# A graph kernel's first 16 index columns loaded by their own transfer, and a stored neutral row for nodes without edges

**Profile.** How to read it: one execution, slowest core, us unless ns; L and a number is a source line. 1 busy time by engine, 2 the same in 40 slices (tenths; PEclk the granted TensorE clock), 3 DMA queues, 4 the chain that set the end, 5 groups by cost and what they waited for, 6 DMA issues and landing times. The chain is left out here.

```text
span 4221.7 us, 41999 instructions
## 1 busy us (share of the span) xinstructions
PE 2259.9 (54%) x6940; PEld 1190.5 (28%) x6940; DVE 2710.8 (64%) x4198; ACT 1723.8 (41%) x1957; POOL 3159.9 (75%) x3324
## 2 busy tenths in 40 slices
PE   3777777777767776766623333333333333333345
PEld 1344444343433443433611111111111111111123
DVE  5555455545554544445547777877787777877896
ACT  2222222222222222222225555655565555655572
POOL 7777777777777777777777777777777777777775
PEclk8665676666666666555556665666666666666566
DMA  5445455544454454454134444444544444444452
GB/s 173 159 150 181 155 173 165 173 165 149 159 178 149 151 176 159 149 167 142 50 93 160 148 162 170 161 159 150 169 170 160 145 165 169 160 157 153 162 179 85
DMA packets 194922, 654.37 MB, mean 155 GB/s; under 512 B 72994, under 2 KB 78169, under 8 KB 180188
## 3 DMA queue, kind: packets, MB, share of 16 engines
q10 hardware_dynamic: 69641, 476.37, 30.2%
q0 software_dynamic: 106080, 162.38, 15.6%
q1 hardware_dynamic: 18931, 12.95, 1.0%
HBM read 379.26 MB, written 272.16 MB: 154 GB/s over the span
## 5 line engine op out<-in xcount | busy, mean ns | idle before, releaser
L970 POOL DMA_INDIRECT fetched<-tab,sources x1575 | 1490.0, 946 | 480.6 <-issue 480.6
L412 POOL DMA_INDIRECT h_src<-h_tab,sources x1566 | 1490.7, 952 | 477.9 <-issue 470.0
L1270 PE MATMUL zb_ps<-fetched,ident 128*128 128x496 f32 (+7 forms) x440 | 408.0, 1018 | 1026.3 <-DMA fetched<-tab,sources 1026.3
L446 PE MATMUL hw<-w_twice,soft 128*128 128x128 f32 x1612 | 522.6, 423 | 525.4 <-DVE msg L644 521.8
L619 DVE TENSOR_SCALAR zc<-z,b1h 128x512 f32<-128x512 f32 x248 | 161.4, 651 | 851.4 <-PE z L431 845.2
L446 PEld LDWEIGHTS hw<-w_twice,soft 128*128 128x128 f32 x1612 | 379.2, 291 | 896.7 <-issue 863.8
L516 ACT ACTIVATE lg<-zc 128x512 f32<-128x512 f32 x248 | 136.7, 551 | 1170.2 <-DVE zc L619 1029.2
L1135 DVE TENSOR_TENSOR_SCAN units<-mask,zb_ps 128x512 f32<-128x512 f32 (+7 forms) x220 | 255.6, 1162 | 403.2 <-PE zb_ps L1270 387.6
L448 PE MATMUL hw<-w_twice,edge 128*128 128x128 f32 x1612 | 467.3, 389 | 0.0
L1012 ACT ACTIVATE wt<-wt 128x496 f32<-128x496 f32 (+7 forms) x220 | 131.4, 597 | 767.2 <-DVE wt L1138 762.4
L1263 PE MATMUL zb_ps<-units,ident 128*128 128x496 f32 (+7 forms) x440 | 312.3, 803 | 243.1 <-DVE pw_ps L1139 237.3
(11 more groups left out here) (231 smaller groups left out, 3388.3 us busy)
## 6 DMA issues: line engine op xcount, KB each, us to landing
rbf<-in_rbf_t ACTq DMA_DIRECT2D x61, 1664.0 KB
s<-rows ACTq DMA_DIRECT2D x48, 1984.0 KB, 7.0
h_src<-h_tab SPq DMA_DIRECT2D x3840, 0.2 KB
fetched<-tab SPq DMA_DIRECT2D x3712, 0.5 KB
edge<-in_ef_t ACTq DMA_DIRECT2D x61, 832.0 KB, 7.9
s<-rows ACTq DMA_DIRECT2D x61, 832.0 KB, 4.5
v<-zeros ACTq DMA_DIRECT2D x61, 832.0 KB, 9.7
vin<-v ACTq DMA_DIRECT2D x48, 992.0 KB
```

The source lines that it names most:

```text
L412: nc.gpsimd.indirect_dma_start(g[k % 2][:, t, :], None, d.h1_tab, bass.IndirectOffsetOnAxis(m.sources[:, edge_at:edge_at + 1], 0)).then_in ...
L446: nc.tensor.matmul(out[:, at:at + P], soft[k % 2][:, col:col + P], m.w2_twice[:, :], start=(r == 0), stop=False, skip_group_check=True)
L970: nc.gpsimd.indirect_dma_start(g[k % G2][:, t, :], None, d.tab2, bass.IndirectOffsetOnAxis(m.sources[:, edge_at:edge_at + 1], 0)).then_inc ...
L1270: nc.tensor.matmul(out[:, :, 1:], m.ident[:, :], g[k % G2][:, 0:SIZES2[k], c].rearrange("p t c -> p c t"), start=False, stop=True, skip_gr ...
```

**Old kernel.**

- median of 3 runs: 4213.47 us (4213.18 to 4214.17)
- profiled execution: 4223.74 us, its span 4221.7 us
- busy: GpSimd (POOL), VectorE (DVE), TensorE (PE), ScalarE (ACT): 3159.9, 2710.8, 2259.9, 1723.8 us
- first gather waits for `sources`: 7.2 us, in one wait
- `sources`, 806 KB, issue to landing: 8.0 us
- `w_twice`, 16 KB, issue to landing: 2.2 us
- multiplication by `has` in the node phase: 5 of 0.48 to 0.96 us
- multiplication by `has` at the end: 8 of 0.22 to 0.69 us

**Task.**

```python
h = maximum(_layernorm(x), 0)
# layer 1
m = h[src] * (softplus_b05(rbf @ W1 + b1) @ W2 + b2) + (edge_f @ W3 + b3)
x = x + segment_sum(m, dst)
h = maximum(_layernorm(x), 0)
# layer 2
ef = concatenate([h[src], h[dst]])
att = relu(ef @ W_lin.T + b_lin)
ex = exp(att - segment_max(att, dst)[dst])
alpha = ex / segment_sum(ex, dst)[dst]
x = x + segment_sum(alpha * ef, dst) @ W_out.T + b_out
```

**Modification.** The first 16 columns of `sources` get a transfer and a semaphore of their own, ahead of everything else on ScalarE's queue, and the raw gathers wait for that one alone; the gathers of the sum phase wait for the rest. `s1` and `s2` get one more row, which SyncE fills at the start of the sum phase from a new tile `none` (ones in the denominator half and zeros in the numerator half for `s2`, zeros for `s1`). `last_i` of a node without edges points at that row, which costs one more VectorE operation on 128x49 elements. The multiplications by `has` in the node phase and at the end are gone, and the semaphores of the two groups of node gathers are shared.

```diff
--- before.py
+++ after.py
@@ -86,6 +86,11 @@
     return [b0 <= b < b1 for b0, b1 in sections].index(True)
 
 
+def agg1_arrivals(n):
+
+    return SECTIONS[n][1] - SECTIONS[n][0] if n < len(SECTIONS) else 0
+
+
 class Chain:
 
 
@@ -207,15 +212,16 @@
             nc.gpsimd.iota(m.early.turn_i[:, :, :], [[1, WB], [NB, P]], base=0, channel_multiplier=0).then_inc(s.iota_ready, 1)
             nc.gpsimd.iota(m.early.table_row_i[:, :], [[1, RC]], base=0, channel_multiplier=RC).then_inc(s.iota_ready, 1)
             nc.gpsimd.iota(m.early.row_base_i[:, :], [[1, 1]], base=-1, channel_multiplier=T).then_inc(s.iota_ready, 1)
-            pool.wait_ge(s.sources_in, 16)
+            pool.wait_ge(s.raw_sources_in, 16)
             for t in range(RAW):
                 nc.gpsimd.indirect_dma_start(m.early.raw[:, t, :], None, d.x,
                                              bass.IndirectOffsetOnAxis(m.sources[:, t:t + 1], 0)).then_inc(s.raw_in, 16)
 
         @block.scalar
         def _(act):
+            act.dma_start(m.sources[:, 0:RAW], d.src_rows[:, 0:RAW]).then_inc(s.raw_sources_in, 16)
+            act.dma_start(m.sources[:, RAW:T], d.src_rows[:, RAW:T]).then_inc(s.sources_in, 16)
             act.dma_start(m.w1_raw[:, :], d.W1).then_inc(s.w_in, 16)
-            act.dma_start(m.sources[:, :], d.src_rows).then_inc(s.sources_in, 16)
             act.dma_start(m.row_at1[:, :], d.src_fetched1).then_inc(s.row_at_in, 16)
             act.dma_start(m.row_at2[:, :], d.src_fetched2).then_inc(s.row_at_in, 16)
             for h in range(2):
@@ -241,6 +247,8 @@
             nc.vector.memset(m.w2_twice[:, :], 0.0).then_inc(s.w23_zero, 1)
             nc.vector.memset(m.w3_twice[:, :], 0.0).then_inc(s.w23_zero, 1)
             nc.vector.memset(m.early.table_i[0:1, 0, :], 0).then_inc(s.table_zero, 1)
+            nc.vector.memset(m.none[:, 0:C], 1.0).then_inc(s.none_set, 1)
+            nc.vector.memset(m.none[:, C:2 * C], 0.0).then_inc(s.none_set, 1)
 
             def centre(n):
                 b0, b1 = SETUP_SECTIONS[n]
@@ -385,12 +393,15 @@
         run_of = lambda k: by_channel(run, k)
         mask_of = lambda k: by_channel(mask[k % 2], k, C // 4)
         block = ctx.enter_context(nc.Block(no_gpsimd_drain=True))
-        s1_rows = d.s1.rearrange("(p t) c -> p t c", t=T)
+        s1_rows = d.s1[0:EDGES_PAD, :].rearrange("(p t) c -> p t c", t=T)
         v_rows = d.v.rearrange("(p t) c -> p (t c)", t=T)
 
         @block.sync
         def _(sp):
             table = d.dst_rows.rearrange("(p c) w -> p c w", c=RC)
+            sp.wait_ge(s.none_set, 2)
+            sp.dma_start(d.s1[EDGES_PAD:EDGES_PAD + 1, :], m.none[:, C:2 * C]).then_inc(s.none_stored, 16)
+            sp.dma_start(d.s2[EDGES_PAD:EDGES_PAD + 1, :], m.none[:, :]).then_inc(s.none_stored, 16)
             sp.wait_ge(s.table_zero, 1)
             sp.dma_start(m.early.table_i[:, 1:, :], table).then_inc(s.table_in, 16)
             sp.dma_start(m.early.table_i[1:RP, 0, :], table[0:RP - 1, RC - 1, :]).then_inc(s.table_in, 16)
@@ -404,6 +415,7 @@
 
         @block.gpsimd
         def _(pool):
+            pool.wait_ge(s.sources_in, 16)
             for k in range(CHUNKS):
                 for t in range(0 if k else RAW, SIZES[k] - (k in FETCHED1)):
                     if k >= 2 and t % GROUP == 0:
@@ -412,6 +424,7 @@
                     nc.gpsimd.indirect_dma_start(g[k % 2][:, t, :], None, d.h1_tab,
                                                  bass.IndirectOffsetOnAxis(m.sources[:, edge_at:edge_at + 1], 0)).then_inc(s.gather1_in[k % 2][t // (2 * GROUP)], 16)
             pool.wait_ge(s.indices_ready, 1)
+            pool.wait_ge(s.none_stored, 32)
             pool.wait_ge(s.rows1_stored, 16 * CHUNKS)
             for b in range(EARLY):
                 nc.gpsimd.indirect_dma_start(m.agg_early[:, b, :], None, d.s1,
@@ -604,7 +617,8 @@
                 dve.wait_ge(s.cnt_ready, TURNS)
                 dve.wait_ge(s.start_in, 16)
                 ch.then_wait(nc.vector.tensor_tensor(m.has[:, :], m.cnt[:, :], m.start[:, :], ALU.is_gt))
-                ch.then_wait(nc.vector.tensor_scalar(m.tmp[:, :], m.cnt[:, :], -1.0, 0.0, ALU.add, ALU.max))
+                ch.then_wait(nc.vector.scalar_tensor_tensor(m.tmp[:, :], m.cnt[:, :], float(-1 - EDGES_PAD), m.has[:, :], ALU.add, ALU.mult))
+                ch.then_wait(nc.vector.tensor_scalar(m.tmp[:, :], m.tmp[:, :], float(EDGES_PAD), None, ALU.add))
                 ch.then_wait(nc.vector.tensor_copy(m.last_i[:, :], m.tmp[:, :]))
 
                 ch.then_wait(nc.vector.scalar_tensor_tensor(m.tmp[:, :], m.start[:, :], float(-SKIP), m.has[:, :], ALU.add, ALU.mult))
@@ -842,7 +856,6 @@
                 part = slice(b0, b1)
                 dve.wait_ge(s.agg_in[n], 16 * (b1 - b0))
                 own = agg[:, b0 - EARLY:b1 - EARLY, :] if n else m.agg_early[:, :, :]
-                ch.then_wait(nc.vector.tensor_tensor(own, own, over_last(m.has[:, part]), ALU.mult))
                 ch.then_wait(nc.vector.tensor_tensor(m.x[:, part, :], m.x[:, part, :], own, ALU.add))
                 variance(nc, ch, s.var2_ready, m.x[:, part, :], xc[:, part, :], h2[:, part, :], stat[:, b0:b1], stat[:, NB + b0:NB + b1])
 
@@ -937,7 +950,7 @@
         nft = [wt[q][0:C + 1, :] for q in range(2)]
         turn, prod = pw, mask_ps
         block = ctx.enter_context(nc.Block(no_gpsimd_drain=True))
-        s2_rows = d.s2.rearrange("(p t) c -> p t c", t=T)
+        s2_rows = d.s2[0:EDGES_PAD, :].rearrange("(p t) c -> p t c", t=T)
         v_rows = d.v.rearrange("(p t) c -> p t c", t=T)
         maxima_rows = d.maxima.rearrange("(p t) c -> p t c", t=T)
 
@@ -978,7 +991,7 @@
             for n, (b0, b1) in enumerate(END_SECTIONS):
                 for b in range(b0, b1):
                     nc.gpsimd.indirect_dma_start(agg[:, b, :], None, d.s2,
-                                                 bass.IndirectOffsetOnAxis(m.last_i[:, b:b + 1], 0)).then_inc(s.agg2_in[n], 16)
+                                                 bass.IndirectOffsetOnAxis(m.last_i[:, b:b + 1], 0)).then_inc(s.agg_in[n], 16)
 
         @block.scalar
         def _(act):
@@ -1226,9 +1239,8 @@
             def divide(n):
                 b0, b1 = END_SECTIONS[n]
                 own = agg[:, b0:b1, :]
-                dve.wait_ge(s.agg2_in[n], 16 * (b1 - b0))
+                dve.wait_ge(s.agg_in[n], 16 * (agg1_arrivals(n) + b1 - b0))
                 ch.then_wait(nc.vector.reciprocal(own[:, :, 0:C], own[:, :, 0:C]))
-                ch.then_wait(nc.vector.tensor_tensor(own[:, :, 0:C], own[:, :, 0:C], over_last(m.has[:, b0:b1]), ALU.mult))
                 nc.vector.tensor_tensor(nf[:, b0:b1, :], own[:, :, C:2 * C], own[:, :, 0:C], ALU.mult).then_inc(s.nf_ready, 1)
 
             def results(n):
@@ -1424,6 +1436,9 @@
         self.w23_zero = sem("w23_zero")
         self.sources_in = sem("sources_in")
         self.raw_in = sem("raw_in")
+        self.raw_sources_in = sem("raw_sources_in")
+        self.none_set = sem("none_set")
+        self.none_stored = sem("none_stored")
         self.raw_var = sem("raw_var")
         self.raw_std = sem("raw_std")
         self.row_at_in = sem("row_at_in")
@@ -1444,9 +1459,8 @@
         self.gather2_in = [sem(f"gather2_in{q}") for q in range(G2)]
         self.found_ready = [sem(f"found_ready{q}") for q in range(2)]
 
-        self.agg2_in = [sem(f"agg2_in{n}") for n in range(len(END_SECTIONS))]
         self.x_in = [sem(f"x_in{n}") for n in range(len(SETUP_SECTIONS))]
-        self.agg_in = [sem(f"agg_in{n}") for n in range(len(SECTIONS))]
+        self.agg_in = [sem(f"agg_in{n}") for n in range(max(len(SECTIONS), len(END_SECTIONS)))]
 
 
 class Dram:
@@ -1474,11 +1488,11 @@
         self.out = out
         self.h1_tab = nc.dram_tensor("h1_tab", [NODES_PAD, C], fp32).ap()
         self.cnt_tab = nc.dram_tensor("cnt_tab", [NODES_PAD + 1, 1], fp32).ap()
-        self.s1 = nc.dram_tensor("s1", [EDGES_PAD, C], fp32).ap()
+        self.s1 = nc.dram_tensor("s1", [EDGES_PAD + 1, C], fp32).ap()
         self.v = nc.dram_tensor("v", [EDGES_PAD, C], fp32).ap()
         self.tab2 = nc.dram_tensor("tab2", [NODES_PAD, 2 * C], fp32).ap()
         self.maxima = nc.dram_tensor("maxima", [EDGES_PAD, C], fp32).ap()
-        self.s2 = nc.dram_tensor("s2", [EDGES_PAD, 2 * C], fp32).ap()
+        self.s2 = nc.dram_tensor("s2", [EDGES_PAD + 1, 2 * C], fp32).ap()
 
 
 class Resident:
@@ -1496,6 +1510,7 @@
         self.has = sb("has", [P, NB])
         self.tmp = sb("tmp", [P, NB])
         self.last_i = sb("last_i", [P, NB], i32)
+        self.none = sb("none", [1, 2 * C])
         self.start_i = sb("start_i", [P, NB], i32)
         self.d0 = sb("d0", [P, 1])
         self.d0_i = sb("d0_i", [P, 1], i32)
```

**Estimate beforehand.** The prediction took GpSimd's nearly unbroken gathers to set the pace: 4213.5 - 4.8 (start) - 0.7 (end) - 1.2 (node phase) = about 4206.8 us, range 4203.8 to 4209.5.

**After the run.** About level: a run takes 0.13% less time than it did.

The changed kernel takes 4208.45 us (median of 22 runs, 4205.8 to 4210.96) where the kernel before took 4213.62 us on the same chips (22 runs, 4211.31 to 4215.62): 5.2 us or 0.12% less, a ratio of 0.9987 with a 95% interval of 0.9982 to 0.9993. That is a small gain, clear of the noise, and inside the predicted range.

A forecast was written before the change was run, and what follows sets the result against it.

The forecast's parts named there:

- three parts: Terms of the forecast sum: 4.8 us at the kernel's start, 0.7 on its last chain, 1.2 in the node phase.
- the size class: Whole kernel: a change within 0.2%, given a chance of 0.71.
- the mechanism: Whole kernel: GpSimd issues gathers nearly without a break, so what it gains early is carried to the end.
- the start: Before the sum phase: first gather 5 to 6 us earlier, part lost again, net 4 to 5.5 us.
- the node phase: Gathers of node rows: five multiplications not waited for, but fewer gathers stretched without them, perhaps 1 us in all.
- The part lost again: Raw gathers: one would now meet VectorE's operation at 7.26 us and lose about 1.1 us.
- The end: Last chain: the 0.69 us multiplication between reciprocal and TensorE's product goes, 0.7 us less.
- The opposite side: All 3,141 edge gathers some 5 ns longer from shifted addresses: 16 us, kernel about 4223 us; slower had chance 0.05.

**Why the prediction was right, and where its terms were off.**

The prediction said 4206.8 us, a gain of 6.7 us made of three parts and within 0.2%; measured were 5.2 us. The direction, the size class and the mechanism held; two of the three sizes didn't. That the sum came within 1.5 us is partly luck: the start was put 1.9 us too high and the node phase 1.1 us too low, and the two errors cancel in part.

- **The main cause of the gain: GpSimd issues gathers without a break, so what it gains early stays gained.** By the traces the start gave 2.9 us, the node phase 2.3 and the end 0.7 at most. Its 3,141 gathers of edge rows take 0.94 to 0.95 us each with 0.30 us between them. With the split transfer alone the kernel took 2.8 us less (4211.84 against 4214.63 us), and with the neutral row alone (one transfer of all index columns again) also 2.8 us less (4211.84 us); together they come to 5.6, and the whole change measured 5.2. For either half alone the interval of the time still holds no change (0.9985 to 1.0003); the traces carry it, since each half shortened its own stage and left the other as it was.

- **The start was mis-sized: 4 to 5.5 us forecast, 2.9 measured.** The step that failed was that the 8 KB of index columns, issued at 0.75 us beside the loads of x, would land 3 to 4.5 us into the kernel, taken from a 16 KB transfer that landed 2.2 us after its issue. They landed 4.6 us after their issue, at about 5.4 us, and the first gather started at 5.62 us. With the loads of x and of the other columns held back until the first columns were in, the same transfer landed after 1.7 us: the other 2.9 us were company. The Trainium skill, "DMA: Bandwidth & Descriptors", section "Queues, rings and completion order", says that each transfer engine takes turns between the queues that have work for it, one packet at a time; these two landings agree, with 4.6 us in company against 1.7 alone. The 16 KB transfer was a poor model, because it was issued at 23 us, when the loads were over.

- **The part lost again was right.** That the second raw gather would now meet the VectorE operation at about 7 us, and lose about 1.1 us, is what the trace shows: it took 2.21 us instead of the usual 0.94 (a later one lost 0.28 us less than before), and of the 3.9 us by which the first gather came forward 2.9 were left when the sum phase began (30.28 us instead of 33.16).

- **The node phase was mis-sized the other way: about 1 us forecast (1.2 in the sum), 2.3 measured.** It was rightly said that nobody waits for the five multiplications by `has`, and that fewer gathers would be stretched. From the first gather of a node's row to the first scatter it took 66.5 us before, 64.5 us with the change, and 66.5 us again with only these multiplications put back; the scatters behind it gave another 0.3 us (64.6 to 64.3). The term that was too small is the stretching: without the multiplications four gathers are stretched there instead of eight, 2.6 us in all instead of 4.6. None of the eight began during a multiplication; they began during VectorE's other operations, which the multiplications had moved. So the length of the removed operations doesn't give the gain. With them put back, the kernel was 3.8 us faster than before (4210.86 against 4214.63 us), and not 5.2.

- **The end was right as far as the product.** The multiplication of 0.69 us between the reciprocal and the product is gone, and the product starts 4.13 us after the reciprocal began, instead of 4.85. Single traces show these 0.7 us at the kernel's end only in part. From the gather of `own_row` to the end the two kernels with the multiplication took 76.4 and 76.6 us, and the four without it 75.7, 76.2, 76.5 and 76.7. In the last two of these TensorE had sat idle for 4.7 us before the product, where it was 2.5 to 3.2 us in the other four, and then ran for about 6.8 us at the lower level of its clock (0.50 of full speed, 1.2 GHz) instead of 3.4. The times bear the term out: the split transfer alone took 4211.84 us, and with the neutral row and the shorter end, but the node phase's multiplications kept, it was 4210.86.

- **The opposite side** was a kernel of about 4223 us, if moved rows or tiles made every gather 5 ns longer. Nothing of the kind happened: the two groups have means of 944 and 949 ns after the change, and 944 and 948 with the split alone, where nothing was moved.

One thing stays open. Where the sum phase drains, GpSimd waited 8.1 us for the last rows before, and 8.05 and 8.08 us with either half alone, but 9.5 us after the whole change, and about 8.7 us with the node phase's multiplications put back or the other loads held back; the three stages above add up to 5.9 us, and this would take 0.6 to 1.4 back. The prediction had no term for it. After the whole change VectorE began on the last gathered rows 2.9 us after GpSimd was through with the last gather, and in the kernel before 1.6 us after it. In the three traces with the longer wait ScalarE had issued its store of the rows of `s1` 0.01 to 0.05 us before the last gather began, and in the other three 0.8 to 1.2 us after that. That such transfers delay the last rows is therefore likely, but no run took them away.

**What to carry to other kernels.**

Where one engine issues back to back from start to end, price every change by what it does to that engine's first instruction and to each instruction's length; work of another engine that nobody waits for can still cost it time without any wait in the profile. The landing of a small transfer is to be taken from a row with the same company, not from one that had the transfer engines to itself. And with gains of a few microseconds in 4,200, compare stages between two marks: two profiled spans here differed by 12.8 us where the medians differed by 5.2.

**What the runs showed of the hardware.**

A gather of GpSimd that starts while VectorE works on two inputs from SBUF doesn't wait visibly: the profile books it as a longer gather. It ended about 0.8 us after VectorE's operation in each of the cases looked at (2.21 us beside the operation that ended at 8.41 us; 1.25, 1.56 and 1.62 us in the node phase with its multiplications put back), while the gather of 9.53 us, which began during a reduction of one tensor, took the usual 0.94 us. Exceptions stand in the trace of the changed kernel, among them a gather at 53.70 us, only 0.02 us behind the start of such an operation of 1.27 us, took 0.94 us, and another at 42.92 us, at the end of a reduction and ahead of conversions and other operations on single tensors, took 1.67 us. Why isn't shown. The Trainium skill, "GPSIMD Engine Reference", section "1. Specifications", says that GpSimd shares its SBUF interfaces with VectorE and contends with VectorE instructions that have two SBUF inputs, and this trace agrees, with 1.25 to 2.21 us instead of 0.94. Removing the node phase's five multiplications, for which nobody waited, was worth 2 us in this way, more than the multiplication on the last chain (0.7 us).

The pace of the gathers also differs between executions: means of 946 and 952 ns in the profiled execution of the kernel before (10 us above the median of its own runs), and 944 and 948 to 949 ns in the one profiled execution of each of the five other kernels. Over 3,141 gathers that is 7.4 to 9.3 us of busy time.
